# Moving the entry of a quantised FFN forward, and the rounding constant behind fp32 transposes

**Trace summary.** How to read it: one execution, slowest core, us unless ns; L and a number is a source line. 1 busy time by engine, 2 the same in 40 slices (tenths; PEclk the granted TensorE clock), 3 DMA queues, 4 the chain that set the end, 5 groups by cost and what they waited for, 6 DMA issues and landing times.

```text
span 282.8 us, 6439 instructions
## 1 busy us (share of the span) xinstructions
PE 239.1 (85%) x2461; PEld 186.9 (66%) x2461; DVE 204.0 (72%) x567; ACT 153.6 (54%) x299; POOL 105.3 (37%) x129
## 2 busy tenths in 40 slices
PE   1956998993875959786789899899899999999994
PEld 1732565783875954343348587697648799999973
DVE  1767989578996299779766969739882568545675
ACT  4539567345798617756446966656421368444410
POOL 9021592012122035973562000501303866701750
PEclk9995799998695699999999999989997999999998
DMA  7998462322300050897600000991010799910222
GB/s 207 330 229 171 110 253 53 70 65 63 108 3 2 2 83 3 147 208 147 74 13 0 2 0 2 100 138 16 29 35 10 113 148 153 173 47 20 65 63 66
DMA packets 21235, 24.90 MB, mean 88 GB/s; under 512 B 11165, under 2 KB 16802, under 8 KB 20980
## 3 DMA queue, kind: packets, MB, share of 16 engines
q0 software_dynamic: 4992, 11.29, 25.6%
q1 hardware_dynamic: 16212, 13.19, 17.0%
HBM read 30.47 MB, written 3.44 MB: 120 GB/s over the span
## 4 chain that ended last, share of the span: by engine, by line
PE 44%; DVE 25%; ACT 7%; issue 7%; POOL 5%; DMA 2%; DVEq 0%; ACTq 0%
PE bank L876 11%; PE bank L888 5%; PE bank L628 5%; PE bank L543 5%; DVE arena_k L1008 3%; PE bank L600 2%; PE bank L719 2%; PE bank L588 2%; PE bank L696 2%; DMA arena_v<-in_w 2%; PE bank L573 2%; PE bank L614 1%; DVE arena L1015 1%; DVE arena L1154 1%; PE bank L762 1%
## 5 line engine op out<-in xcount | busy, mean ns | idle before, releaser
L628 PE MATMUL bank<-tri,idh 128*128 128x512 f16 x182 | 46.5, 384 | 0.0
L628 PEld LDWEIGHTS bank<-tri,idh 128*128 128x128 f16 x182 | 16.9, 99 | 13.7 <-issue 0.6
L1795 POOL TENSOR_TENSOR rs<-arg,mhalf 128x1 f32<-128x1 f32 (+1 forms) x20 | 13.1, 686 | 26.4 <-DVE arg L943 22.6
L1819 POOL TENSOR_TENSOR arena<-arena,ri 128x432 f32<-128x432 f32 x8 | 7.5, 942 | 37.9 <-DVE ri L1068 37.9
L1872 POOL DMA_INDIRECT arena<-x_scratch,arena x14 | 14.8, 1055 | 17.6 <-DVE arena L1434 13.6
L1393 DVE TENSOR_TENSOR arena<-bank,arena 128x360 f32<-128x360 f32 x16 | 8.3, 530 | 14.4 <-PE bank L876 12.4
L559 PE MATMUL bank<-arena,arena_k 96*128 96x288 f16 (+2 forms) x144 | 18.3, 286 | 0.0
L876 PE MATMUL bank<-arena,arena_v 96*128 96x180 f16 x192 | 17.4, 254 | 0.3 <-DVE arena L1380 0.3
L876 PEld LDWEIGHTS bank<-arena,arena_v 96*128 96x128 f16 x192 | 16.7, 103 | 1.1 <-DVE arena L1380 0.8
L1748 ACT ACTIVATE arena<-bank 128x360 f32<-128x360 f32 x16 | 7.3, 468 | 17.5 <-PE bank L876 17.5
L1885 POOL DMA_INDIRECT arena_v<-y_scratch,arena x10 | 10.1, 1014 | 16.3 <-DMA y_scratch<-arena 13.5
(11 more groups left out here) (289 smaller groups left out, 645.5 us busy)
## 6 DMA issues: line engine op xcount, KB each, us to landing
arena_v<-in_w POOLq DMA_DIRECT2D x8, 384.0 KB, 6.3
arena_k<-in_w POOLq DMA_DIRECT2D x8, 384.0 KB, 8.5
arena_v<-in_xT SPq DMA_DIRECT2D x6, 288.0 KB, 4.0
arena_v<-in_wqkv SPq DMA_DIRECT2D x3, 576.0 KB, 11.4
arena_v<-v_scratch SPq DMA_DIRECT2D x32, 54.0 KB
v_scratch<-arena SPq DMA_DIRECT2D x4, 384.0 KB, 3.2
arena_v<-in_w POOLq DMA_DIRECT2D x8, 192.0 KB, 7.4
arena_k<-in_w POOLq DMA_DIRECT2D x8, 192.0 KB, 9.5
```

Of the source, the lines that this page charges most:

```text
L628: mm(bank[IDLE][:, :], idh[:, :], tri[:, 0:1].broadcast_to([128, 512]), start=True, stop=True)
L1795: g.tensor_tensor(rs[0:r, o + i:o + i + 1], arg[0:r, o + i:o + i + 1], half_[0:r, 0:1], ALU.pow).then_inc(sem_out, 1)
```

**Old kernel.**

| | before |
|---|---|
| time, median of 3 runs | 284.89 us (283.71 to 285.74) |
| the profiled execution | 284.74 us, span 282.8 us |
| TensorE busy | 239.1 us (85%) |
| VectorE busy | 204.0 us (72%) |
| ScalarE busy | 153.6 us (54%) |
| GpSimd busy | 105.3 us (37%) |
| matmuls of `keep_awake` (L628) | 182, 46.5 us |
| mean granted TensorE clock | 0.936 of full speed |
| chain of waits that ended last | TensorE 44%, VectorE 25%, ScalarE 7%, issue 7%, GpSimd 5% |

**Computes.**

```python
def activation_quant(x):
    scale = 127.0 / jnp.maximum(jnp.max(jnp.abs(x), axis=-1, keepdims=True), EPS_Q)
    return jnp.clip(jnp.round(x * scale), -128, 127) / scale

def bitlinear(x, w, g):
    x_norm = rmsnorm(x, g)
    x_q = x_norm + jax.lax.stop_gradient(activation_quant(x_norm) - x_norm)
    w_q = w + jax.lax.stop_gradient(weight_quant(w) - w)
    return jnp.einsum('bsd,od->bso', x_q, w_q)
h = bitlinear(x, w_in, g_in)
up, gate = jnp.split(h, 2, axis=-1)
y = jax.nn.silu(gate) * up
return bitlinear(y, w_out, g_out)
...
h = h + _L0_attn_ref(_layernorm(h, axis=-1), ...)
h = h + _L0_ffn_ref(_layernorm(h, axis=-1), ...)
h = h + _L1_attn_ref(_layernorm(h, axis=-1), ...)   # TTT
h = h + _L1_ffn_ref(_layernorm(h, axis=-1), ...)    # 8 experts, top 2
```

**Change tried.**

- The output projections 0 to 2 stand one step earlier in the attention pipeline, and so do their residuals.
- `ttt_weights` on VectorE (the weights of the TTT stage) becomes `state_weights`, one step earlier, with fewer operations; the rest (`rowb`, `gam2`, `wb`) is done by GpSimd behind the last softmax product, and signalled with `rows_made`.
- The input of the FFN is formed as (h - mean) x g_in in one operation; its reciprocal deviation `rs` enters the row maximum and the scale. Tiles 3 and 4 take their residual inside the second group.
- The rounding constant is taken off by ScalarE when it evacuates the transposes, which are fp32 now instead of fp16; the pass of ScalarE ahead of them is gone for xi. For yi, scale and constant are applied by ScalarE in one pass, where VectorE did a pass and ScalarE another.
- GpSimd issues the loads of experts 4 to 6 ahead of its powers 0 to 2, and those of 0 to 3 between powers 2 and 3. The negation of expert 0 stands behind the x1 transposes, its second load behind the FFN.
- Idle matmuls: 8 instead of 20 ahead of the FFN, 2 instead of 3 and 2 (5) instead of 4 (8) per tile.

```diff
-            if s >= PAIRS + 1:
-                plan("wo", s - PAIRS - 1)
+            if PAIRS <= s < PAIRS + 3:
+                plan("wo", s - PAIRS)
...
+            if e == 4:
+                wait_full(pool, "S", PAIRS - 1)
+                pool.wait_ge(wo_lo, 1)
...
-            keep_awake(20)
+            keep_awake(8)
...
-                pe.wait_ge(q_ready, i + 1)
-                bv = bk[0:HF, :].bitcast(F16)
+                pe.wait_ge(x_round, i + 1)
                 for j in range(2):
-                    ins = tr(bv[:, 128 * j:128 * j + r], xi[0:r, i, HF * j:HF * j + HF], idh[0:r, 0:r])
+                    ins = tr(bk[0:HF, 128 * j:128 * j + r], xc[0:r, i, HF * j:HF * j + HF], idf[0:r, 0:r])
...
                 for m in range(4):
-                    ins = tr(bv[:, 128 * m:128 * m + r], yi[0:r, i % 2, 128 * m:128 * m + 128], idh[0:r, 0:r])
+                    ins = tr(bk[:, 128 * m:128 * m + r], sg[0:r, i % 4, 128 * m:128 * m + 128], idf[0:r, 0:r])
                 fills(ins, "yiT", i)
-                keep_awake(3)
+                keep_awake(2)
...
-                keep_awake(8 if i == 3 else 4)
+                keep_awake(5 if i == 3 else 2)
...
-            def ttt_weights():
+            def state_weights():
...
-                if s >= PAIRS + 2:
-                    residual(s - PAIRS - 2)
-                if s == PAIRS + 2:
-                    ttt_weights()
-            residual(2)
-            residual(3)
-            for i in range(3):
-                st_.do(normalise(NT + i + 1, i, last=False))
-            residual(4)
+                if s == PAIRS + 1:
+                    state_weights()
+                if s >= PAIRS + 1:
+                    residual(s - PAIRS - 1)
...
                 for i in range(g0, g1):
                     r = rows_of(i)
-                    st_.do(v.tensor_tensor(xc[0:r, i, :], xc[0:r, i, :], row("g_in", r), ALU.mult))
+                    if g0:
+                        residual(i)
+                    st_.settle()
+                    st_.then(v.scalar_tensor_tensor(out=xc[0:r, i, :], in0=h[0:r, i, :], scalar=mv[0:r, i, 0:1], in1=row("g_in", r),
+                                                    op0=ALU.subtract, op1=ALU.mult))
+                    st_.do(v.tensor_reduce(am[0:r, i:i + 1], xc[0:r, i, :], AX.X, ALU.max, apply_absolute_value=True))
+                dve.wait_ge(ln_pow, NT + g1)
...
+                st_.then(v.tensor_tensor(am[:, c], am[:, c], rs[:, c], ALU.mult))
                 st_.then(v.tensor_scalar(am[:, c], am[:, c], 1e-5, None, ALU.max))
-                st_.do(v.tensor_scalar(c1[:, c], am[:, c], mwd[:, 0:1], None, ALU.mult))
                 st_.then(v.reciprocal(qs[:, c], am[:, c]))
-                st_.then(v.tensor_scalar(qs[:, c], qs[:, c], 127.0, None, ALU.mult))
+                st_.then(v.scalar_tensor_tensor(out=qs[:, c], in0=qs[:, c], scalar=127.0, in1=rs[:, c], op0=ALU.mult, op1=ALU.mult))
...
-                    st_.do(v.tensor_scalar(c2[0:r, i:i + 1], am2[0:r, i:i + 1], mwd[0:r, 1:2], None, ALU.mult))
-                    st_.then(v.reciprocal(qs[0:r, i:i + 1], am2[0:r, i:i + 1]))
-                    st_.then(v.tensor_scalar(qs[0:r, i:i + 1], qs[0:r, i:i + 1], 127.0, rr, ALU.mult, ALU.mult))
-                    v.tensor_scalar(sg[0:r, i % 4, :], sg[0:r, i % 4, :], qs[0:r, i:i + 1], MAGIC, ALU.mult, ALU.add).then_inc(y_round, 1)
+                    st_.then(v.reciprocal(qs[0:r, i:i + 1], am2[0:r, i:i + 1]))
+                    v.tensor_scalar(qs[0:r, i:i + 1], qs[0:r, i:i + 1], 127.0, rr, ALU.mult, ALU.mult).then_inc(y_scale, 1)
+                    st_.do(v.tensor_scalar(c2[0:r, i:i + 1], am2[0:r, i:i + 1], mwd[0:r, 1:2], None, ALU.mult))
...
+                if s == PAIRS:
+                    act.wait_ge(loaded("wa"), 16)
+                    a(wa16[:, 0], wa[:, :, :], ACT.Copy).then_inc(tw_hi, 1)
...
-                if s == 8:
-                    act.wait_ge(wq_sum, 2)
-                    a(wiq[:], stage13[:], ACT.Identity, bias=nmagic[0:HF, 0:1]).then_inc(wq_done, 1)
-            negate_high(act, 0)
+            act.wait_ge(wq_sum, 2)
+            a(wiq[:], stage13[:], ACT.Identity, bias=nmagic[0:HF, 0:1]).then_inc(wq_done, 1)
...
-                    act.wait_ge(y_round, i + 1)
-                    if i >= 2:
-                        wait_full(act, "yiT", i - 2)
-                    a(yi[0:r, i % 2, :], sg[0:r, i % 4, :], ACT.Identity, bias=nmagic[0:r, 0:1]).then_inc(yi_done, 1)
+                    act.wait_ge(y_scale, i + 1)
+                    a(sg[0:r, i % 4, :], sg[0:r, i % 4, :], ACT.Identity, bias=pmagic[0:r, 0:1],
+                      scale=qs[0:r, i:i + 1]).then_inc(yi_done, 1)
...
+            negate_high(act, 0)
...
-            expert_high(pool, 0)
-            for i in range(NT):
+            for name in ("wvT", "wa", "tables"):
+                pool.wait_ge(loaded(name), 16 * len(TABLES) if name == "tables" else 16)
+            st_.do(g.tensor_tensor(rowb[:, 0:D], row("tb", TR), row("vb", TR), ALU.subtract))
+            st_.do(g.tensor_tensor(gam2[:], row("tg", TR), row("tg", TR), ALU.mult))
+            st_.then(g.tensor_tensor(wb[:, :, 0:D], wa[:, :, D:2 * D], wb[:, :, D:2 * D], ALU.subtract))
+            for j in range(2):
+                st_.do(g.tensor_tensor(wb[:, j, 0:D], wb[:, j, 0:D], row("tg", HF), ALU.mult))
+            st_.then(g.tensor_tensor(rowb[:, 0:D], rowb[:, 0:D], row("tg", TR), ALU.mult))
+            pool.sem_inc(rows_made, 1)
+            weight_low(0, wa, wa16)
+            for e in (4, 5, 6):
+                expert_high(pool, e)
+            for i in range(3):
                 power(ln_arg, NT + i + 1, i, 0, ln_pow)
-            weight_low(0, wa, wa16)
-            for e in range(1, E - 1):
+            for e in range(4):
                 expert_high(pool, e)
+            for i in range(3, NT):
+                power(ln_arg, NT + i + 1, i, 0, ln_pow)
...
-            expert_low(pool, 0)
             for i in range(NT):
                 power(ln_arg, 2 * NT + i + 1, i, 0, ln_pow)
...
+            expert_low(pool, 0)
             expert_low(pool, 1)
```

More of the change, by code:

```diff
@@ L119, in tower @@
         junk = carve(at, FH)
-        yi = carve(at, 2, FH, dt=F16)
         yiT = carve(at, 2, 4, 128, dt=F16)
-        xi = carve(at, NT, D, dt=F16)
         xiT = carve(at, 2, T, rows=HF, dt=F16)
@@ L227, in tower @@
         warm = sb("warm", [128, 1])
-        ones, nmagic = sb("ones", [128, 1]), sb("nmagic", [128, 1])
+        ones, nmagic, pmagic = sb("ones", [128, 1]), sb("nmagic", [128, 1]), sb("pmagic", [128, 1])
         kw = sb("kw", [128, NT])
@@ L248, in tower @@
         exped, rinved, normed, hbias = sem("exped"), sem("rinved"), sem("normed"), sem("hbias")
-        x_round, q_ready, yg_done, sq_done, arg2, pow2, y_round, yi_done = (sem(n) for n in (
-            "xi_rounded", "xi_quantised", "y_times_g", "ysq_done", "y_arg", "y_pow", "y_rounded", "yi_quantised"))
+        rows_made = sem("ttt_rows_made")
+        x_round, yg_done, sq_done, arg2, pow2, y_scale, c1_done, yi_done = (sem(n) for n in (
+            "xi_rounded", "y_times_g", "ysq_done", "y_arg", "y_pow", "y_scale", "c1_done", "yi_quantised"))
         wq_part, wq_sum, wq_done = sem("weight_sums"), sem("weights_rounded"), sem("weights_quantised")
@@ L620, in _ @@
                     scores(s + 1)
-                if s >= PAIRS + 1:
-                    output_projection(s - PAIRS - 1)
+                if PAIRS <= s < PAIRS + 3:
+                    output_projection(s - PAIRS)
             for i in range(3, NT):
@@ L657, in _ @@
             bk = claim(pe, "wz")
-            pe.wait_ge(bdw1_done, 1)
+            pe.wait_ge(bdw1_done, 2)
             pe.wait_ge(loaded("wkn"), 16)
@@ L670, in _ @@
                 pe.wait_ge(yi_done, i + 1)
-                bv = bk[:, :].bitcast(F16)
                 for m in range(4):
-                    ins = tr(bv[:, 128 * m:128 * m + r], yi[0:r, i % 2, 128 * m:128 * m + 128], idh[0:r, 0:r])
+                    ins = tr(bk[:, 128 * m:128 * m + r], sg[0:r, i % 4, 128 * m:128 * m + 128], idf[0:r, 0:r])
                 fills(ins, "yiT", i)
-                keep_awake(3)
+                keep_awake(2)
                 wait_evac(pe, "yiT", i)
@@ L724, in new_state @@
                 if u == 0:
-                    pe.wait_ge(bdw1_done, 2)
+                    pe.wait_ge(bdw1_done, 3)
                     for j in range(2):
@@ L1020, in _ @@
                 kq_low(hp, 0)
-            def ttt_weights():
-                for name in ("w1s", "bd", "wvT", "wa", "bmask"):
+            def state_weights():
+                for name in ("w1s", "bd"):
                     dve.wait_ge(loaded(name), 16)
+                st_.do(v.tensor_reduce(b1m[:], row("b1", TR).rearrange("p (a b) -> p a b", b=TD), AX.X, ALU.add))
                 st_.then(v.tensor_reduce(wmean[:, :], w1s[:, :, :], AX.X, ALU.add))
+                st_.do(v.tensor_scalar(b1m[:], b1m[:], 1.0 / TD, None, ALU.mult))
```

(38 more changed lines are left out.)

**Effect.** The kernel now needs 3.7% less time.

The changed kernel takes 274.52 us (median of 10, 273.55 to 275.0) against 285.05 us (283.62 to 286.59) of the kernel before: ratio 0.9627, 95% interval 0.9602 to 0.9652, 10.5 us less. The profiled execution of the changed kernel took 276.46 us.

What follows compares the result with a forecast made beforehand. The prediction took a serial hand-over between VectorE, ScalarE and GpSimd to bound the kernel where the change acts. 5 + 3.5 + 1 - 0.5 = 9 us off 284.9 gave 275.9, predicted as 276 us, range 272 to 281.

Steps and rivals of the forecast that it cites:

- the entry: From attention's end into the FFN: GpSimd's first scaling starts near 114 instead of 119.40, a gain of about 5 us.
- the cost set against the gains: FFN and seam to the next stage: fp32 transposes and the negation of expert 0 cost 0.5 us.
- the loop: FFN loop: rounding and a small product leave VectorE's cycle, 3.8 to near 2.9 us per tile, 3.5 us over four.
- two GpSimd issues: End of the FFN loop: issues of 0.86 and 0.93 us on the chain move behind it, worth 1 us.
- the hold: Entry: one more output projection ahead of the last values keeps the last attention output near 102, not 101.
- GpSimd's order of loads: Entry: twelve DMA issues ahead of GpSimd's first scaling are issued earlier, counted within the gain of about 5 us.
- The rival: FFN and next stage: fewer idle matmuls lower TensorE's clock, giving back everything and more, 288 us; slower had chance 0.05.
- The later stages inherit: Stages behind the FFN: they simply inherit the summed gain of 9 us.

**Why the prediction was right, and which of its terms were off.**

The change cut the kernel from 285.05 to 274.52 us, by 10.5; the forecast was 276 us, 9 less, with a range from 272 to 281. The terms of its sum did not all come out: the entry was put 1.3 us too low, and the cost set against the gains became a gain.

**The main cause** was foreseen: the stretch from the end of the attention to the TTT stage was a serial chain between VectorE, ScalarE and GpSimd, and the change took work off it in two places that add. In the traces, from a softmax product that both kernels share, the TTT stage comes 11.0 us earlier: 6.3 us by the entry (up to GpSimd's first scaling of the FFN), 4.7 us from there on. With the FFN loop alone put back the kernel took 278.5 us, and with the new loop alone in the kernel before it took 281.7 us; in the traces the loop was worth 3.7 us taken out and 3.5 us put in.

**The loop, forecast at 3.5 us and 1 us for two GpSimd issues: right in mechanism and size.** The cycle per tile was forecast near 2.9 us and is 2.83 instead of 3.79. ScalarE's waits for VectorE in it fell from 6.6 to 2.1 us over four tiles. From 120.78 to 126.18 us, two tiles, ScalarE goes from pass to pass with no gap above 0.1 us, and each of VectorE's two products starts 0.09 us after ScalarE's SiLU of the same tile ends. So ScalarE's four passes set the cycle there, as was said; behind that it waits 0.2 to 0.4 us per tile for VectorE. From the first tile's scale (VectorE's first step towards the factor of the tile's second rounding) to the last it is 15.44 us before, 14.40 with the old loop in the changed kernel, 12.29 with the new loop in the kernel before, and 10.89 in the changed kernel: 3.2 to 3.5 for the loop, and 1.0 to 1.4 for the rest, which fits the two issues, though no run moved them alone. The idle matmuls, of which there are fewer now, have no part in this: with their old counts back it is 10.90.

**The entry, forecast at 5 us: right in direction, too small by 1.3 us.** The forecast said that the last attention output would come 2 us earlier, held back by one more output projection ahead of the last values. It came 2.7 us earlier, and with the projections put back to their old step it came another 1.0 us earlier, so the hold was real; but the saved residual behind it is worth the same, and the forward move of the projections nets nothing that these traces can show: GpSimd's first scaling of the FFN comes 31.80 us behind the shared softmax product with the projections late, and 31.72 with them early. What brought the output forward was that the state weights (4.3 us on VectorE before) no longer stand right in front of it. Giving half of them to GpSimd accounts for 0.9 us of that, half of the 1.9 us that they take on VectorE when put back there: beside GpSimd's work two other VectorE operations take 0.8 us longer.

What the forecast of the entry did not count stands behind that output. VectorE's first product of the FFN is done 5.3 us earlier than before, 2.7 by the output and 2.6 behind it. In the kernel before, one VectorE operation on 128x3 elements took 1.65 us, beside a GpSimd subtraction on the TTT weights (GpSimd and VectorE rows of its timeline):

```profile
111.48 1.63 POOL L1799 TENSOR_TENSOR arena_k<-wa,arena_k 96x768 f16<-96x768 f32 x1 [0.53 <-ACT arena_k L1602]
111.49 1.65 DVE L1127 TENSOR_SCALAR am<-am 128x3 f32<-128x3 f32 x1
```

In the changed kernel that subtraction runs at 97.63, and the same operation takes 0.17 us:

```profile
97.63 1.65 POOL L1783 TENSOR_TENSOR arena_k<-wa,arena_k 96x768 f16<-96x768 f32 x1 [0.18 <-POOL rows L1811]
...
109.05 0.17 DVE L1111 TENSOR_SCALAR am<-am 128x3 f32<-128x3 f32 x1
```

Those are 1.48 of VectorE's 2.6 us. By themselves they would not have moved GpSimd's first scaling, since its DMA issues held that until 1.05 us after the product: both had to go. The cause is read from the overlap of the two rows (the operation ends 0.03 us behind GpSimd's) and from another VectorE operation, a scaling of 108x12 elements. It takes 0.17 us in the kernel before; 0.84 us in the changed kernel and 1.39 us in the one with the projections late, where that subtraction runs beside it and ends 0.02 to 0.03 us before it; and 0.17 us again with the weights back on VectorE, where the subtraction is over by then. No run moved the subtraction alone. The Trainium skill, page "SBUF — State Buffer", section "Who interferes with whom", says that VectorE and GpSimd share one pair of ports under an exclusive lock; these rows agree, as the ends lie 0.02 to 0.03 us apart.

**GpSimd's order of loads: mis-sized by being lumped.** The forecast named the earlier issue of these loads as one of the reasons why the first scaling starts earlier, within its 5 us. In the kernel before it cost 1.05 us (product done at 118.35, scaling at 119.40). With the old order put back into the changed kernel the first scaling comes 3.4 us later, and the kernel took 277.8 us: the earlier VectorE's product is ready, the more of the twelve issues of 0.52 to 0.60 us still lie in front of it. The move was a condition of the entry's gain rather than a small part of it.

**The 0.5 us of cost, for fp32 transposes and the negation of expert 0: outweighed by a gain that was not forecast.** Four fp32 transposes take 0.60 to 0.63 us instead of 0.38, but from the last tile's scale to the TTT stage it is 0.66 us shorter than before (9.73 us against 10.39). That is the work of the idle matmuls: with their old counts back it is 10.43 us, as the last tile's transposes then stand behind eight of them. With those old counts this stretch is 0.2 us longer than it is with the old loop in the changed kernel (10.24 us), so part of the cost may be there, hidden by the 0.7 us of the idle matmuls, for which the forecast had no term. The negation lies in ScalarE's wait for the first products of the TTT stage, which shrank from 3.45 to 0.92 us. Another 0.48 us that was not forecast went the other way, between GpSimd's first scaling and the first tile's scale (3.59 us against 3.11).

**The rival, a TensorE clock at its lower level for want of idle matmuls, did not come true in the changed kernel's trace**: its granted clock is 1.00 from 104 to 137 us. With the old counts of idle matmuls put back the kernel took 275.2 us, no faster. Such a drop did occur in the traced execution of the kernel with part of the weights put back on VectorE, whose granted clock was 0.72 from 112 to 118 us: eight matmuls took 3.43 us there instead of 1.89, so it cost 1.5 us, far from the 12 us by which the rival would have needed to lose. The same eight idle matmuls stand ahead of that stretch in the changed kernel, where the clock was 1.00, so their number alone does not decide it.

**The later stages inherit**: from the first row of the TTT stage to the end of the span it is 133.9 us against 134.5.

**What to carry to other kernels.**

Where several engines hand small work round in a cycle, look for the pass that sits on the longest hand-over and give it to an engine that already makes a pass over the same data: here a scale and a constant were added to one ScalarE pass for 0.09 us, taking the constant off again made another pass 0.1 us longer, and VectorE's 0.90 us left the cycle. An engine that issues DMAs in order is a queue like any other: work that arrives earlier meets more of it, so its list has to be reordered along with the gain. Before moving an operation forward, ask what the operations behind it then wait for: three projections one step earlier took as much from the last values as they saved behind them.

**What the runs showed of the hardware that was not expected.**

A VectorE operation that runs beside a GpSimd arithmetic operation can last until that one ends: 1.65 us instead of 0.17 on 128x3 elements, 0.84 and 1.39 us instead of 0.17 on 108x12. Likewise, a subtraction with both inputs in SBUF took 1.06 us beside GpSimd's work at one place of the changed kernel, against 0.54 to 0.61 at others. Work given to GpSimd is therefore not all off VectorE: six operations that take 1.9 us there were worth 0.9, as two others grew by 0.8.

Executions reach the same point behind the same code up to 3.1 us apart (81.69 to 84.78 us for the shared softmax product), and in the latest of them TensorE's granted clock was 0.69 in a window where the trace of the kernel before has 1.00. Between single traces, stretches from a shared row are to be compared, not absolute times.
